# Attention: 24 and 28 score tasks ahead of the units in place of 26 and 32, the maxima turned later in each half, and their parts moved straight from tile to operand

### What does this kernel compute?

```python
def _L2_attn_ref(x, Wq, Wk, Wv, Wo):
...
    q = (x @ Wq.T).reshape(B, S, N_HEADS, HEAD_DIM).transpose(0, 2, 1, 3)
...
    scores = jnp.einsum('bhqd,bhkd->bhqk', q, k) / math.sqrt(HEAD_DIM)
    mask = jnp.triu(jnp.full((S, S), -jnp.inf, dtype=scores.dtype), k=1)
    probs = jax.nn.softmax(scores + mask[None, None], axis=-1)
    out = jnp.einsum('bhqk,bhkd->bqhd', probs, v)
...
def _L1_ffn_ref(...):
...
    att = jnp.einsum('bqhd,bkhd->bhqk', q, k) / np.float32(np.sqrt(hd))
    p = jax.nn.softmax(att, axis=-1)
    o = jnp.einsum('bhqk,bkhd->bqhd', p, v).reshape(B, S, D) @ wo + x
```

### Which lines change?

It moves the split of the 32 score tasks between a unit and the unit before (EARLY: 24 for full, 28 for causal), and the step after which the maxima are turned (TURN_AT). Each part of the maxima goes by a DMA of its own from the tile `ms` into its row of the query operand as soon as it is cut, with no stop in DRAM. So that this can be one transfer, the query operand and its copy in DRAM are laid out with the half of the queries outermost, and a unit's queries are loaded in two DMAs for each side of the operand in place of one. In the causal prologue the first maxima are placed ahead of `store_cut(3)`.

```diff
-            TURN_AT = ((4, 1), (4, 1)) if full else ((0, 3), (1, 1))
-            EARLY = 26 if full else 32
+            TURN_AT = ((5, 1), (5, 1)) if full else ((1, 1), (3, 1))
+            EARLY = 24 if full else 28
...
-            qs = dram(f"{tag}_q", [UNITS, 3, rows4, SEQ], BF16)
+            qs = dram(f"{tag}_q", [UNITS, 2, 3, rows4, CHUNK], BF16)
...
-            mt = dram(f"{tag}_m", [2, 3, GROUP * CHUNK], BF16)
...
-            Qop = [c(SLOTS * SEQ, BF16).rearrange("p (j t) -> p j t", j=SLOTS) for _ in range(3)]
+            Qop = [c(SLOTS * SEQ, BF16).rearrange("p (h j t) -> p h j t", h=2, j=SLOTS) for _ in range(3)]
...
-            N_OPS = 4 * SIDES
+            N_OPS = 5 * SIDES
...
-                        sp.dma_start(Qop[par][at:at + R],
-                                     q.rearrange("u a d t -> u (a d) t")[u:u + 1, :,
-                                                                         side * m:(side + 1) * m]
-                                     .to_broadcast([3, 3 * hd, m])).then_inc(operands[par], 16)
+                        for h in range(2):
+                            n = SLOTS * CHUNK
+                            sp.dma_start(Qop[par][at:at + R, h, :, :].rearrange("r j t -> r (j t)"),
+                                         q[u:u + 1, h, :, side * n:(side + 1) * n]
+                                         .to_broadcast([3, 3 * hd, n])).then_inc(operands[par], 16)
...
-                def store_max(u, qc):
-                    sp.wait_ge(s.mps, 2 * u + qc + 1)
-                    sp.dma_start(mt[qc].rearrange("i (r t) -> r i t", t=P), ms[0:16, qc, :, :])\
-                        .then_inc(max_stored[qc], 16)
-
-                def load_max(u, par, qc):
-                    sp.wait_ge(max_stored[qc], 16 * (u + 1))
-                    for side in range(SIDES):
-                        at = P // SIDES * side + MAX_ROW
-                        sp.dma_start(Qop[par][at:at + 3, :, qc * CHUNK:(qc + 1) * CHUNK],
-                                     mt[qc].rearrange("i (j t) -> i j t", j=GROUP)[
-                                         :, side * SLOTS:(side + 1) * SLOTS, :])\
-                            .then_inc(max_placed[qc], 16)
-
                 def put_max(u, par, qc):
-                    store_max(u, qc)
-                    load_max(u, par, qc)
+                    hn = 2 * u + qc
+                    for i in range(3):
+                        if i < 2:
+                            sp.wait_ge(s.msk, 3 * hn + 2 * i + 1)
+                        else:
+                            sp.wait_ge(s.mps, hn + 1)
+                        for side in range(SIDES):
+                            at = P // SIDES * side + MAX_ROW + i
+                            sp.dma_start(Qop[par][at:at + 1, qc, :, :].rearrange("a j (q t) -> a (j q) t", t=P),
+                                         ms[4 * SLOTS * side:4 * SLOTS * (side + 1), qc, i, :])\
+                                .then_inc(max_placed[qc], 16)
...
                 if full:
                     put_max(0, 0, 0)
                 else:
-                    store_max(0, 0)
+                    put_max(0, 0, 0)
                     store_cut(3)
-                    load_max(0, 0, 0)
...
-                            pe.wait_ge(max_placed[qc], 16 * SIDES * (u + 1) + 1)
+                            pe.wait_ge(max_placed[qc], 48 * SIDES * (u + 1) + 1)
```

More of the change, by code:

```diff
@@ L686, in place_of, with queries, keys @@
                 return P // SIDES * (j // SLOTS), j % SLOTS
-            def score_rows(op, j, cols):
+            SHIFTED = MAX_ROW + 3 if SIDES == 2 else P
+            def queries(op, j, rows, half, first, end):
                 at, slot = place_of(j)
-                return op[at:at + MAX_ROW, slot, cols]
-            def shifted_rows(op, j, cols):
+                return op[at:at + rows, half, slot, first:end]
+            def keys(op, j, rows, first, end):
                 at, slot = place_of(j)
-                return op[at:at + (MAX_ROW + 3 if SIDES == 2 else P), slot, cols]
+                return op[at:at + rows, slot, first:end]
             halves = []
@@ L782, in attention @@
             s = sems(tag, "we tab stats rstd rstd1 xn tp xT vec pool proj rope cut0 rem1 cut1 cut2 qfirst kfirst qst0 kst0 qst1 kst1 opsA "
-                          "vps vcp ops0 ops1 ops2 kneg vset vx s sread mtp mcp mps ml0 ml1 mst0 mst1 st ex msk "
+                          "vps vcp ops0 ops1 ops2 kneg vset vx s sread mtp mcp mps ml0 ml1 st ex msk "
                           "av ocp ost0 ost1 nl0 nl1 nl2 nl3 oT y x up gel tri ye xe lt ln lb lc")
@@ L793, in attention, with words @@
             max_placed = (s.ml0, s.ml1)
-            max_stored = (s.mst0, s.mst1)
             sums_stored = (s.ost0, s.ost1)
             sums_loaded = (s.nl0, s.nl1, s.nl2, s.nl3)
-            N_OPS = 4 * SIDES
+            N_OPS = 5 * SIDES
             N_FIRST = 2 * SIDES
             N_CUT = 16 * 2 * (HG if HG < 8 else 3)
-            def words(op):
-                return op.rearrange("p j t -> p (j t)").bitcast(F32)
+            def words(op, order):
+                return op.rearrange(order).bitcast(F32)
             def table(sp):
@@ L809, in load @@
                 def load(u, par):
-                    q, k = (w.rearrange("u a (d j) t -> u a d (j t)", j=GROUP) for w in (qs, ks))
+                    q = qs.rearrange("u h a (d j) t -> u h (a d) (j t)", j=GROUP)
+                    k = ks.rearrange("u a (d j) t -> u a d (j t)", j=GROUP)
                     for side in range(SIDES):
                         at, m = P // SIDES * side, SLOTS * SEQ
-                        sp.dma_start(Qop[par][at:at + R],
-                                     q.rearrange("u a d t -> u (a d) t")[u:u + 1, :,
-                                                                         side * m:(side + 1) * m]
-                                     .to_broadcast([3, 3 * hd, m])).then_inc(operands[par], 16)
+                        for h in range(2):
[3 more added lines that the diff above has]
+                                         .to_broadcast([3, 3 * hd, n])).then_inc(operands[par], 16)
                         for n in range(3):
@@ L902, in load_first @@
                         at = P // SIDES * side
-                        for src, op in ((q0, Qop[0]), (k0, Kop[0])):
-                            sp.dma_start(op[at:at + R, :, t0:t0 + CHUNK],
+                        for src, op in ((q0, Qop[0][at:at + R, half, :, :]),
+                                        (k0, Kop[0][at:at + R, :, t0:t0 + CHUNK])):
+                            sp.dma_start(op,
                                          src.rearrange("c (d j) t -> (c d) j t", j=GROUP)[
@@ L910, in store_cut @@
                     b, t0 = ch // 2, (ch % 2) * CHUNK
-                    for side, to in ((0, qs), (1, ks)):
+                    for side in range(2):
                         sp.wait_ge(s.cut2, 2 * ch + side + 1)
+                        to = ks[:, :, :, t0:t0 + CHUNK] if side else qs[:, ch % 2]
                         if HG < 8:
                             for g in range(HG):
-                                sp.dma_start(to[b * HG + g, :, :, t0:t0 + CHUNK].rearrange("a r t -> r a t"),
+                                sp.dma_start(to[b * HG + g].rearrange("a r t -> r a t"),
                                              cut[ch][side][g * rows4:(g + 1) * rows4, :, :])\
@@ L919, in store_cut @@
                             for part in range(3):
-                                sp.dma_start(to[b * HG:(b + 1) * HG, part, :, t0:t0 + CHUNK],
+                                sp.dma_start(to[b * HG:(b + 1) * HG, part],
                                              cut[ch][side][:, part, :]).then_inc(cut_stored[b][side], 16)
@@ L1042, in scores @@
                         last = nc.tensor.matmul(at[:, k0 // CHUNK, 0:n],
-                                                score_rows(Qop[par], j, slice(q0, q0 + P)),
-                                                score_rows(Kop[par], j, slice(k0, k0 + n)), start=True,
+                                                queries(Qop[par], j, MAX_ROW, half, qb * P, (qb + 1) * P),
+                                                keys(Kop[par], j, MAX_ROW, k0, k0 + n), start=True,
                                                 stop=True)
@@ L1141, in unit @@
                                 ps[:, ring_bank(item), off:CHUNK],
-                                shifted_rows(Kop[par], j, slice(kb * P, (kb + 1) * P)),
-                                shifted_rows(Qop[par], j, slice(qc * CHUNK + off, (qc + 1) * CHUNK)),
+                                keys(Kop[par], j, SHIFTED, kb * P, (kb + 1) * P),
+                                queries(Qop[par], j, SHIFTED, qc, off, CHUNK),
                                 start=True, stop=True).then_inc(s.st, 1)
@@ L1290, in preset @@
                 def preset(par):
-                    fill(words(Qop[par]), 0.0)
```

(5 more changed lines are left out.)

### Where does the old version spend its time?

How to read it: one execution, slowest core, us unless ns; L and a number is a source line. 1 busy time by engine, 2 the same in 40 slices (tenths; PEclk the granted TensorE clock), 3 DMA queues, 4 the chain that set the end, 5 groups by cost and what they waited for, 6 DMA issues and landing times. The chain is left out here.

```text
span 2857.3 us, 50838 instructions
## 1 busy us (share of the span) xinstructions
PE 2612.2 (91%) x19260; PEld 983.7 (34%) x19308; DVE 2273.6 (80%) x3516; ACT 1876.6 (66%) x3739; POOL 528.1 (18%) x847
## 2 busy tenths in 40 slices
PE   6989798899999999889978999999999799978878
PEld 2437444122222222523322222222227323335346
DVE  5567545899999997588858999999984888855983
ACT  3212322599999998556655999999995566655203
POOL 0000001111111100122322111011102322222861
PEclk9999999799999999899987999999999899989989
DMA  4210121300000000311114000000000311010000
GB/s 138 83 55 2 49 89 55 141 22 22 21 22 22 20 14 27 90 65 44 41 32 145 22 22 21 19 19 19 21 27 15 107 42 51 31 31 30 0 0 17
DMA packets 71997, 120.82 MB, mean 42 GB/s; under 512 B 16905, under 2 KB 44041, under 8 KB 68586
## 3 DMA queue, kind: packets, MB, share of 16 engines
q1 hardware_dynamic: 71754, 117.57, 12.8%
HBM read 94.19 MB, written 23.33 MB: 41 GB/s over the span
## 5 line engine op out<-in xcount | busy, mean ns | idle before, releaser
L1335 ACT ACTIVATE arena<-ps 128x512 f32<-128x512 f32 (+3 forms) x2816 | 1426.6, 570 | 267.6 <-PE ps L1140 176.3
L1463 DVE TENSOR_REDUCE arena<-ps 128x1 f32<-128x1024 f32 x1024 | 1172.6, 1216 | 23.8 <-PE ps L1042 22.3
L1042 PE MATMUL ps<-arena 61*128 61x512 bf16 (+4 forms) x2816 | 852.2, 381 | 45.2 <-DVE arena L1463 21.0
L1140 PE MATMUL ps<-arena 64*128 64x512 bf16 (+4 forms) x2768 | 826.3, 371 | 46.1 <-ACT arena L1335 19.7
L1069 PE MATMUL ps<-arena 128*32 128x256 f32 (+2 forms) x9200 | 806.8, 422 | 0.4 <-POOL arena L1420 0.4
L1465 DVE CUSTOM_DVE_ANT_0 ps<-ps,arena 128x896 f32<-128x896 f32 (+7 forms) x512 | 376.3, 785 | 83.3 <-PE ps L1042 79.1
L1140 PEld LDWEIGHTS ps<-arena 64*128 64x128 bf16 (+1 forms) x2816 | 184.6, 95 | 703.4 <-ACT arena L1335 564.2
L1069 PEld LDWEIGHTS ps<-arena 128*32 128x32 f32 x9200 | 181.3, 108 | 422.5 <-ACT arena L1335 211.5
L1042 PEld LDWEIGHTS ps<-arena 61*128 61x128 bf16 (+1 forms) x2816 | 192.4, 96 | 168.6 <-DVE arena L1463 84.9
L356 PE MATMUL ps<-xnT,moe_up 128*128 128x512 f32 x448 | 214.8, 605 | 0.0
L1389 POOL TENSOR_TENSOR arena<-arena,ones 16x128 bf16<-16x128 f32 x96 | 43.3, 451 | 904.1 <-ACT arena L1320 847.6
(11 more groups left out here) (252 smaller groups left out, 2474.6 us busy)
## 6 DMA issues: line engine op xcount, KB each, us to landing
arena<-m_w SPq DMA_DIRECT2D x40, 256.0 KB, 3.2
arena<-f_q SPq DMA_DIRECT2D x60, 144.0 KB
arena<-f_k SPq DMA_DIRECT2D x180, 48.0 KB
arena<-in_w SPq DMA_DIRECT2D x4, 2048.0 KB, 9.9
arena<-a_q SPq DMA_DIRECT2D x14, 576.0 KB
arena<-a_k SPq DMA_DIRECT2D x42, 192.0 KB
a_q<-arena SPq DMA_DIRECT2D x44, 96.0 KB, 2.0
a_k<-arena SPq DMA_DIRECT2D x44, 96.0 KB, 2.1
```

Of the source, the lines that this page charges most:

```text
L1042: last = nc.tensor.matmul(at[:, k0 // CHUNK, 0:n], score_rows(Qop[par], j, slice(q0, q0 + P)), score_rows(Kop[par], j, slice(k0, k0 + n)), ...
L1140: nc.tensor.matmul(ps[:, ring_bank(item), off:CHUNK], shifted_rows(Kop[par], j, slice(kb * P, (kb + 1) * P)), shifted_rows(Qop[par], j, sl ...
L1335: nc.scalar.activation(pr[:, (at % 2) * 4 + j, off:CHUNK], ps[:, ring_bank(item), off:CHUNK], ACT.Exp).then_inc(s.ex, 1)
L1463: nc.vector.tensor_reduce(top, src, AXX, ALU.max).then_inc(s.sread, 1)
```

### How fast was the old version?

| | us |
|---|---|
| time, median of 3 runs | 2858.91 (2856.68 to 2861.28) |
| the profiled execution's own time | 2859.06 |
| its span | 2857.3 |
| TensorE matmul busy | 2612.2 (91%) |
| VectorE busy | 2273.6 (80%) |
| ScalarE busy | 1876.6 (66%) |
| row maxima, full (L1463), 1024 of them | 1172.6 |
| row maxima, causal (L1465), 512 of them | 376.3 |

### Faster or slower?

New time over old: 1.0238, so slower.

The changed kernel takes 2928.89 us (2928.03 to 2930.97), the kernel before 2860.1 us in the same job: a ratio of 1.0238, 95% interval 1.0224 to 1.0252, so 2.4% slower. The profiled spans are 2927.4 and 2857.3 us.

| us | before | after | difference |
|---|---|---|---|
| start to first full attention | 541.2 | 538.3 | -3.0 |
| first full attention, its units | 597.6 | 614.0 | +16.4 |
| up to the causal one | 96.7 | 94.7 | -2.0 |
| first causal attention, its units | 248.1 | 268.0 | +19.8 |
| up to the second full one | 65.1 | 64.8 | -0.3 |

The account below looks back on a forecast made before the run. It took VectorE and TensorE to share the limit in full units and TensorE to set the pace in causal ones. Terms of -4.6 (full), -10.4 (causal gains) and +11 (causal wait) gave -4 us, 2855 us, range 2845 to 2869.

Parts of the forecast that it names:

- One transfer in place of two gives back as much as the later turn takes: Full units: the later turn costs 2.28 us of the maxima's time, one transfer returns about as much, so no wait counted.
- The slack: Full units, before the change: the maxima's load from DRAM was issued 2.0 us ahead of its use.
- The step on the causal turn: Causal units: the turn must wait for the four widest tasks; 0.8 us new wait in each of 14 units, 11 us.
- The strongest way to the other side: Causal units: the turn costs its full 2.4 us in all 14 units, +34 in place of +11, giving 2878 us.
- fewer tasks ahead: Before the units: they start sooner, gaining 4.6 us over the full attentions; half of 4.8 us for each causal one.
- each causal attention's last unit: Last causal unit: without the stop in DRAM, about half of 5.9 us of the 7.85 us wait goes, 2.8 us.

### Why was the prediction wrong?

The prediction was 2855 us, little changed, in a range of 2845 to 2869; the kernel took 2928.89 us. It looked at the two places that decided, and took the cost far too small in both: it set no wait at all for the full attentions, which became 33.8 us longer, and 11 us of wait for the causal ones, which became 39.8 us longer.

**The main cause, about half of it in each kind of attention.** In the full attentions (+16.4 and +17.4 us in the trace) the maxima are turned one step later and then wait for SyncE, which issues six small transfers one after the other at 0.68 us each, so they arrive about half a microsecond too late for nearly every one of the 64 halves. With the two transfers of one of the three parts left out these units took 596.9 and 597.5 us in place of 614.0 and 614.8; with the new route but the maxima turned as early as before they took 597.4 and 597.3. In the causal attentions (+19.8 and +20.0 us) the four widest score tasks now fall into the first step of a short half, and TensorE stands still for their row maxima. With only the number of tasks ahead put back from 28 to 32 these units took 247.5 and 247.0 us in place of 268.0 and 267.1.

**"One transfer in place of two gives back as much as the later turn takes", so no wait in the full units: this step failed.** It took the way through DRAM as two latencies against one, and set no price on the issuing engine, nor did it count that a half of a full unit needs six of the new transfers (three parts, two sides). In the trace of before a load of the maxima took SyncE 0.26 us and their store 0.32, so three issues per half cost about 0.9 us. The new form isn't in that trace; after the change it cost 0.68 us, six of them, 4.05 us. The direct route thus ended its last issue 2.6 us after the last cut, the old one 2.0 us where its store landed at once. Put back alone under the late turn, the old route brought the loss of the full units from 16.4 and 17.4 us down to 8.9 and 8.6. The Trainium skill, "DMA: Bandwidth & Descriptors", section "Issuing engines are not separate DMA queues", says that the time to start a DMA on the sequencer "is usually small relative to the DMA itself". In this case it isn't: an issue took 0.68 us for 2 KB, where some 1.75 us passed from the start of the last one to the matmul that waited for it.

**The slack was read off one half.** The load of the maxima issued 2.0 us ahead of its use stood behind a store that took 3.37 us to land, beside a unit's loads of queries and keys; over the 64 halves of the old kernel it was anything from 1.42 to 5.1 us, 1.8 in the median. Where the store landed at once, the parts were ready 6.8 us after the turn (3.1 to the last cut, 2.0 to the end of the last issue, some 1.7 to the first exponential), and the exponential came 9.0 us after it: 2.2 us of slack. The later turn takes just these 2.2 us. So with the late turn and the old route most halves hardly waited, and the loss of 8.9 and 8.6 us came mostly from 13 of 62 halves with a late store, which waited 15.4 us in all. The direct route needs 3.1, 2.6 and 1.5 us, 7.2 in all, and is about 0.45 us late in every half, which is the wait that was measured. That a late turn would use up the slack was right; how much of it there was, one row couldn't tell.

**The step on the causal turn had the mechanism and missed the size.** The turn does wait for all four of the widest maxima, as the prediction said. It set 0.8 us of new wait for a unit; measured, at full clock, are +2.64 us in the first half and -0.65 in the second, 2.0 us in all, and this is idle time of TensorE alone (2.03 us before, 3.97 after, at 28.2 us of work in both). The waits are at the turn (1.00 us) and, not counted, at the third and fourth task themselves, which find no free bank (0.52 and 0.58 us). Over the 14 units that is 28 us in place of 11. The lower clock (next) added some 10 us, which makes up nearly all of the 39.8. The strongest way to the other side that the prediction named, 2.4 us in each unit and 2878 us, was nearer for this term, but the wait in the full units was missing from it.

**With the idle time the clock fell too, which the prediction had no term for.** Two of the first causal attention's first halves took 13.15 and 14.19 us in place of 11.97, with the granted clock at 0.87 and 0.76 of full speed, where the kernel before held 9.33 us in each. The two windows, and the first one split where the clock fell (columns: stretch and its length; busy time and number of instructions of TensorE, its weight loads, VectorE, ScalarE and GpSimd; granted clock; DMA share and GB/s):

```profile
1313.39:1326.54 13.15, 10.74 (x69) 3.63 (x69) 10.01 (x33) 6.65 (x18) 4.58 (x9) 0.87 0.07 18
...
1379.02:1393.21 14.19, 11.85 (x69) 3.82 (x69) 10.00 (x33) 6.74 (x19) 4.59 (x9) 0.76 0.08 23
...
1313.39:1319.10 5.71, 3.61 (x23) 1.11 (x22) 5.62 (x12) 3.43 (x7) 0.64 (x1) 1.00 0.01 3
1319.10:1322.50 3.40, 3.40 (x17) 1.07 (x17) 0.88 (x7) 1.14 (x3) 2.27 (x5) 0.50 0.10 20
```

The first two windows hold the same number of matmuls (x69) as those at full clock, in 1.5 and 2.6 us more of TensorE's busy time: in them the clock fell for a while to the lower of its two levels, 1.2 GHz, after TensorE had stood still in the same half (2.10 us of the 5.71 before it fell). Three halves of the second causal attention did the same (12.98, 12.92 and 13.11 us, at 0.87). Over the three kernels that have the four widest tasks at the head of the half, 15 of the 36 first halves of middle units (the second to the seventh of eight) had such a fall; over the three that don't, none of 36. The first half of each attention's first unit took 13.92 and 13.42 us at 0.62 and 0.77, against 9.25 and 9.14 at 0.83 and 0.84 before; in the first attention the clock was already at its lower level when the units began. Against 11.97 us for each, these halves make 5.3 us of the first causal attention's 19.8 and 4.5 us of the second's 20.0. The Trainium skill, "TensorE: Matmul & The Clock Gate", section "What's actually happening", puts it as "the default state is throttled, and activity releases the throttle"; the trace agrees in this, that the granted clock fell where TensorE stood still and was back at 1.00 later in its dense work.

**The gains.** The stretches ahead of the units got shorter by 3.0, 2.0, 0.3 and 1.8 us, 7.1 us where the prediction set 9.4 for fewer tasks ahead (4.6 and 4.8). It was there only with both parts of the change (one trace of each): with the new timing and the old route the same stretches were 3.5 us longer in all than before, and with the new route and turn and the old number of tasks ahead 1.7 us longer. In the causal attentions TensorE still waits 3.8 and 3.3 us before the first unit for the maxima's transfers, which are issued right behind the loads of the next unit. The 2.8 us that were set for each causal attention's last unit, by a shorter route, came only in part, and only with the old number of tasks ahead: 1.9 and 1.8 us with nothing but the route changed, 2.6 and 1.8 with the new turn as well. With 28 tasks ahead that unit's first half took 16.84 and 17.03 us against 17.10 and 16.08 before. Before, TensorE had waited 7.85 us there in the second causal attention; in the changed kernel it was 5.65 (timeline):

```profile
2578.86 1.82 SPq L834 DMA_DIRECT2D arena<-arena  x3
...
2583.97 1.51 PE L1138 MATMUL ps<-arena 128*128 128x512 bf16 x3 [5.65 <-DMA arena<-arena]
```

The store of the maxima before, issued at 2511.45, and these transfers, issued at 2578.86, both come right behind six loads of the attention's sums that SyncE issues first, so a shorter route shortens only what follows.

What stays open: why a transfer from tile to one row of an operand costs SyncE 0.635 us, busy, while a load of three rows from DRAM costs it 0.26; no run changed the shape of these transfers alone. That the shape can matter is seen in the causal load of the maxima: with the operand laid out as before, where each of its three rows falls into four pieces of 1 KB, it cost 0.73 us, and with the new layout, where each is one piece of 4 KB, 0.23 us for the same 12 KB.

### What carries over to other kernels?

A route with fewer hops is not a shorter one if it has more transfers: count the issues of the engine that sends them, with the duration that the trace shows for that form, and set the end of the last issue against the moment of use. When work that was done ahead is moved back into a stage, look at which pieces come first: the four longest at the head of a short stage, with a wait on all of them behind it, cost 2.0 us of pure idle time in a unit although the sums of work over the unit were unchanged. And a slack that is to be spent has to be read over many rounds of the loop, not from one: here it lay between nearly nothing and 2.2 us, by how late a store landed.

### What was not expected of the hardware?

The issue on SyncE of a 2 KB transfer within on-chip memory (8 partitions to one row) is 0.635 us busy in the median of 384, 0.68 us from one to the next; the one of 4 KB (16 partitions to one row) 0.56 to 0.57 us; the load of three rows from DRAM that it replaced, 0.26 us in the full attentions but 0.73 us in the causal ones (0.23 us there once the rows of the operand were one piece each), and the store 0.32 us. The store to DRAM landed in 1.4 us at best, 3.4 us in a half beside a unit's loads, and up to 13.0 us in the causal prologue. In some causal units TensorE's clock fell to its lower level for part of the half after idle stretches of 0.52, 0.58 and 1.00 us (15 of 36 halves over three kernels), and in others with the same stretches it held.
